# First attention layer of a two-layer kernel: who rounds q and k, how scores are loaded, and a new order of four queues

## The chip, the cores and the metric

The kernel runs on the 8 NeuronCores of one Trainium2 chip. Each core handles one sequence of the batch of 8, and all of them run the same program without talking to each other. The metric is the device time in microseconds (us) of the slowest core. A core has five engines with instruction queues of their own, each worked off in order: TensorE (PE), VectorE (DVE), ScalarE (ACT), GpSimd (POOL) and SyncE (SP, which starts DMAs here). They are tied together by semaphores only.

## The reference

The input x is (8, 512, 128). A layer of Stieltjes attention on the normalised x is added to x, and then six layers of local attention with a feed-forward part each. Only the first layer is touched by the change:

```
x = x + attn(layernorm(x))              # 16 heads of 8, causal, 512 tokens
s = Q K^T / sqrt(8)
lam = max(s) + 1
4 times:  d = max(lam - s, 1e-6)
          w = 1/d  (masked);  f = sum(w) - 1;  fp = -sum(w*w)
          lam = lam - f / fp            # one Newton step for each row
p = 1/(lam - s), normalised;  out = p V Wo^T
```

## The kernel before

The program has a first part, `stage1` (the Stieltjes attention), and a second part, `stage2` (the six layers). The second part is not changed, and it starts when the first has written its output, turned, into SBUF.

The 16 heads are worked in four quads of four heads. The queries and keys of a quad come out of TensorE as a bank of PSUM each (`queries`, `keys`; `psM`, `psO`). The score matmul wants them split in a high and a low part, in fp32r: VectorE writes the high part into `high` (L651) and then the low part into `qT` or `kT` (L653); both together are `split`. The scores of a quad are made in three parts that go by blocks of 128 tokens (`score.q.part`; L368 the product, L374 the mask). VectorE copies them from PSUM into `S` and keeps the row minima (`load`, L606), from which comes the first lambda (`first_lam`, L612).

A Newton step of one quad is an item: ScalarE takes 1/sqrt(S + lam) of each head into `W` (`root.i.h`, four instructions at L497), one of three engines squares it (`square.i.h`: ScalarE L503, GpSimd or VectorE L286), VectorE takes sum and sum of squares with bn_stats (`moments.i.h`, L617), and seven small VectorE instructions (L628 to L641) make the new lambda (`update.i`). There are 16 items of four heads each, in the order of quads 0 1 0 1 0 2 1 0 2 1 3 2 3 2 3 3. Item i uses half `i % 2` of W, so a root waits for the moments of two items before, and for the update of the same quad's last item.

After the fourth item of a quad, lambda is added to the queries (`split_lam`, L661 to L664 on VectorE; `turn_lam`, L438 on TensorE; `add_lam`, L668), the scores are made anew with lambda inside (`final.q.part`, L365), ScalarE takes the root from PSUM into `WF` (`rf`, L514 to L521), an engine squares it (`wf`: ScalarE L508, GpSimd or VectorE L292), and TensorE weighs the values (`weigh`, L422); `copy`, `turn` and `out` (L528, L430, L673, L676) finish the quad.

The order on each engine is written out by hand in four tables, `PE_STEPS`, `ACT_STEPS`, `POOL_STEPS` and `DVE_STEPS`, worked off by `run`; a name in a table is the step, the numbers are quad and part, or item and head. `square_due` finds from the tables which engine has a square. The engines' waits are in the steps' functions:

```python
def square(engine, unit, i, h):
    unit.wait_ge(s_root, i * QUAD + h + 1)
    w = W[:, i % WRING, h, :]
    engine.tensor_tensor(w, w, w, ALU.mult).then_inc(square_due(i, h)[0], 1)
```

## Time and profile before

| | us |
|---|---|
| median of 3 runs | 679.77 (679.12 to 680.22) |
| the profiled execution's own time | 683.29 |
| its span on the slowest core (core 1) | 681.3 |
| spans of the 8 cores | 670.5 to 681.3 |
| first part, from the span's start to the second part's first instruction on core 1 | 231.36 |

The profile is one execution, on its slowest core, which is core 1. Busy shares over the whole span are PE 76%, DVE 75%, ACT 70%, POOL 50%, but they mix two programs: in the first part TensorE waits most of the time, in the second it is busy nine tenths and more. Times below are from the start of the span. A group of instructions "x4" is four of them in a row, and its duration is from the start of the first to the end of the last. Neighbours on one engine can overlap by about 0.1 us, so that a sum of durations is a little more than the time they take.

### The profile page before, as it was taken

How to read it: one execution, taken by the hardware profiler on the slowest of the kernel's cores; microseconds unless marked ns; L12 is line 12 of the kernel's file. 1: busy time of each engine (PE TensorE's matmuls, PEld its weight loads, DVE VectorE, ACT ScalarE, POOL GpSimd, SP SyncE). 2: the span in 40 equal slices, each digit the busy share in tenths (PEclk: the TensorE clock that was granted, in tenths of full speed). 3: DMA queues.
4: the chain of work that ended last, by engine and by line, in shares of the span. 5: the costliest groups of instructions: out<-in, count | busy, mean ns of one | idle time of the engine just before them, and what ended most of it. 6: DMA issues, size and time to landing. Idle time of an engine off the chain costs nothing.

```text
span 681.3 us, 19378 instructions; the slowest of 8 cores (670.5 to 681.3 us)
## 1 busy us (share of the span) xinstructions
PE 520.7 (76%) x7888; PEld 359.6 (53%) x7888; DVE 511.0 (75%) x1042; ACT 474.3 (70%) x768; POOL 339.5 (50%) x212
## 2 busy tenths in 40 slices
PE   2854401233357688999999999999999999999985
PEld 1422200111123446777777767686867676867663
DVE  3699999999982575778687777777786768776842
ACT  2259999999795354585868676867677676858552
POOL 1115968878720173727282827373636454545420
PEclk9999999975576587999999999999999999999996
DMA  8000000000000355443835293518361738072610
GB/s 225 33 1 1 0 0 1 0 0 1 0 1 0 78 123 146 96 118 99 216 87 127 61 243 95 130 33 222 113 159 32 179 111 193 18 172 70 146 44 15
DMA packets 37750, 57.71 MB, mean 85 GB/s; under 512 B 3808, under 2 KB 30944, under 8 KB 36384
## 3 DMA queue, kind: packets, MB, share of 16 engines
q1 hardware_dynamic: 37664, 56.49, 32.9%
q8 instruction: 63, 1.03, 0.6%
q14 instruction: 23, 0.19, 0.1%
HBM read 19.26 MB, written 0.26 MB: 29 GB/s over the span
## 4 chain that ended last, share of the span: by engine, by line
PE 49%; DMA 5%; DVE 3%; issue 3%; ACT 3%; SPq 2%; POOL 1%; POOLq 0%; DVEq 0%; ACTq 0%
PE pb L947 12%; PE pb L1010 7%; PE pb L963 6%; PE pb L1022 5%; PE pb L982 4%; DMA vr<-v 4%; PE pb L1044 3%; PE pb L956 3%; PE pb L992 2%; PE pb L1027 2%; PE pb L1062 1%; SPq L878 1%; PE pb L1035 1%; PE pb L973 1%; DMA qkn<-nf 1%
## 5 line engine op out<-in xcount | busy, mean ns | idle before, releaser
L286 POOL TENSOR_TENSOR W<-W 128x1280 f32<-128x1280 f32 x47 | 108.0, 2319 | 77.3 <-ACT W L497 77.3
L1285 DVE TENSOR_TENSOR m<-pb,tab 128x1024 f32<-128x1024 f32 x96 | 111.9, 1217 | 25.0 <-ACT sq L1118 24.3
L497 ACT ACTIVATE W<-S,lam 128x512 f32<-128x512 f32 (+3 forms) x256 | 118.5, 549 | 17.0 <-DVE lam L612 16.0
L1252 POOL TENSOR_TENSOR pr<-pr,rsum 128x512 f32<-128x512 f32 x48 | 49.5, 1042 | 160.0 <-DVE rsum L1332 160.0
L1246 POOL TENSOR_TENSOR m<-m 128x1024 f32<-128x1024 f32 x48 | 112.2, 2357 | 0.0
L617 DVE BATCH_NORM_STATS2 stats<-W 128x6 f32<-128x512 f32 (+3 forms) x256 | 103.4, 477 | 1.0 <-ACT W L503 0.7
L1304 DVE SCALAR_TENSOR_TENSOR nf<-pb,m 128x1024 f32<-128x1024 f32 x48 | 58.7, 1222 | 42.0 <-POOL m L1246 16.4
L1240 POOL TENSOR_TENSOR sqs<-sq 128x512 f32<-128x512 f32 x48 | 61.1, 1274 | 41.5 <-ACT sq L1118 41.4
L1118 ACT ACTIVATE sq<-pb 128x1024 f32<-128x1024 f32 x48 | 49.3, 1027 | 31.0 <-PE pb L947 31.0
L1123 ACT ACTIVATE pb<-pb,cst 128x512 f32<-128x512 f32 x48 | 31.7, 661 | 39.7 <-PE pb L963 39.7
L982 PEld LDWEIGHTS pb<-qkn 64*32 64x32 f32 x3072 | 45.1, 107 | 25.0 <-issue 25.0
L1010 PE MATMUL pb<-pT,vr 64*64 64x32 f32 x1536 | 49.9, 223 | 5.2 <-DMA vr<-v 3.4
L982 PE MATMUL pb<-qkn 64*32 64x64 f32 x3072 | 52.8, 218 | 0.0
L1010 PEld LDWEIGHTS pb<-pT,vr 64*64 64x64 f32 x1536 | 43.6, 136 | 15.7 <-issue 8.4
L963 PE MATMUL pb<-sqs,ones 128*128 128x512 f32 x96 | 49.7, 621 | 2.4 <-POOL sqs L1240 2.4
L947 PE MATMUL pb<-xs,wqkv_sb 128*128 128x256 f32 x192 | 50.0, 408 | 1.4 <-PEq L159 1.2
L1010 PE MATMUL pb<-pT,v 64*64 64x32 f32 x1536 | 49.6, 221 | 0.9 <-issue 0.9
L368 PE MATMUL psD<-kT,qT 26*128 26x512 f32 (+3 forms) x64 | 17.3, 586 | 42.3 <-DVE S L606 34.9
L1327 DVE TENSOR_REDUCE sums<-pr 128x8 f32<-128x512 f32 x48 | 32.5, 678 | 20.8 <-ACT pr L1156 20.2
L947 PE MATMUL pb<-xs,wqkv_odd 128*128 128x256 f32 x192 | 46.0, 382 | 0.0
L947 PEld LDWEIGHTS pb<-xs,wqkv_sb 128*128 128x128 f32 x192 | 38.4, 205 | 12.9 <-issue 7.8
L1010 PEld LDWEIGHTS pb<-pT,v 64*64 64x64 f32 x1536 | 44.1, 137 | 0.7 <-issue 0.5
(143 smaller groups left out, 1059.8 us busy)
## 6 DMA issues: line engine op xcount, KB each, us to landing
...
```

Source lines behind the costliest of these rows:

```text
L286: engine.tensor_tensor(w, w, w, ALU.mult).then_inc(square_due(i, h)[0], 1)
L497: ins = nc.scalar.activation(W[:, i % WRING, h, c], S[:, q % SRING, h, c], ACT.Abs_reciprocal_sqrt, bias=lam[:, q, m:m + 1])
L617: ins = nc.vector.bn_stats(out=stats[:, i % 2, h * NBLK + u, :], in_=W[:, i % WRING, h, UOFF[u]:UOFF[u] + UNIT[u]])
L947: mm = pe.matmul(o[:, to * CT:(to + 1) * CT], wqkv[layer(n) % 2][:, g, i * P:(i + 1) * P], xs[layer(n) % 2][:, tokens(n)], start=True, sto ...
L963: pe.matmul(o, ones4[:, :], sqs[:, g % 2, :], start=True, stop=True)\
L982: mm = pe.matmul(o[c:c + 32, w:w + 2 * WIN], qkn[r:r + DH2, g, hh, 0, first + WIN:first + 2 * WIN], qkn[r:r + DH2, g, hh, 1, first:first + ...
L1010: mm = pe.matmul(o[c:c + DH2, w:w + WIN], src[r:r + 64, k, head * DH2:(head + 1) * DH2], pT[r:r + 64, g % 2, q:q + WIN], start=True, stop= ...
L1240: nc.gpsimd.tensor_tensor(sqs[:, g % 2, :], sq[:, g % 2, 0, :], sq[:, g % 2, 1, :], ALU.add)\
L1246: nc.gpsimd.tensor_tensor(m1[:, g % 2, :, :], m1[:, g % 2, :, :], m2[:, g % 2, ::-1, :], ALU.add)\
L1252: nc.gpsimd.tensor_tensor(x, x, rsum[:, g % 2, :].unsqueeze(2).broadcast_to([P, 8, 2 * WIN]), ALU.mult)\
L1285: nc.vector.tensor_tensor(out[:, g % 2, :, :].rearrange("p b n -> p (b n)"), bank(f"qk{g}"), tab[:, n % 2, kind, :, :, :].rearrange("p b a ...
L1304: nc.vector.scalar_tensor_tensor(out=nf[:, g % 2, :, :], in0=bank(f"norm{g}").unsqueeze(1).broadcast_to([P, 2, 2 * CT]), scalar=1e12, in1= ...
```

## The change

Five things change, all of them in the first part.

- The high halves of q and k are steps of their own (`high`, `low`), and `high` may be on ScalarE (`high_act`, an Identity activation that reads PSUM). Six of the eight are on ScalarE: all but those of the keys of quads 0 and 1. The low halves stay on VectorE. The signal `s_high` becomes one for q and one for k.
- `score.q.part` becomes `score.q.part.half`, and `load` becomes `load.q.part.half`: TensorE makes and VectorE loads the scores of two heads in a step, so that other steps can stand between. `first_lam` is a step of its own (`lam0`), and waits for all three parts.
- The identity matrix has a signal of its own (`ident_in`), and TensorE turns the normalised x (`turn_h`) ahead of its waits for the other constants, the masks and `cleared`.
- The four tables are new. Of the squares, ScalarE has 9 (before 16), GpSimd 54 (47), VectorE 1 (1). Of the twelve `wf`, ScalarE has 7 (8), GpSimd 4 (2), VectorE 1 (2).
- The updates of lambda, and the rings of S and W, are as before.

TensorE at the start of the first part, before: turn_h (L316), queries.0 (L321), keys.0 (L325), then the first scores (L368, L374) and values.0 (L330).

```order
L316 MATMUL psM<-ident,hin 128x128 x4
L321 MATMUL psM<-hT,wqk 128x512
L325 MATMUL psO<-hTs,wqk 128x512
L368 MATMUL psD<-kT,qT 128x512 x2
L374 MATMUL psD<-cmaskb,identb 128x128 x2
L368 MATMUL psD<-kT,qT 128x512 x2
L374 MATMUL psD<-cmaskb,identb 128x128 x2
L330 MATMUL psM<-wvo,hT 128x32 x4
```

The same place on TensorE in the changed kernel, where L330 is turn_h, L339 keys, L335 queries, L385 and L391 the scores, L344 the values:

```order
L330 MATMUL psM<-ident,hin 128x128 x4
L339 MATMUL psO<-hTs,wqk 128x512
L335 MATMUL psM<-hT,wqk 128x512
L339 MATMUL psO<-hTs,wqk 128x512
L385 MATMUL psD<-kT,qT 128x512 x2
L391 MATMUL psD<-cmaskb,identb 128x128 x2
L385 MATMUL psD<-kT,qT 128x512 x2
L391 MATMUL psD<-cmaskb,identb 128x128 x2
L344 MATMUL psM<-wvo,hT 128x32 x4
```

The keys of quad 0 are now ahead of its queries, and the keys of quad 1 stand between them and the first scores.

VectorE around the update of item 14 and the start of item 15, the last one, before: moments (L617), the update (L628 to L641), then wf.2.0 (L292), square.15.1 (L286), and a moments.

```order
L668 TENSOR_TENSOR qT<-qT,psM 128x512
L617 BN_STATS stats<-W 128x6 x12
L628 TENSOR_TENSOR psX<-stats,psX 128x16x2
L630 TENSOR_TENSOR psX<-psX,stats 128x16x2
L632 TENSOR_TENSOR psX<-psX,stats 128x16x2
L634 TENSOR_REDUCE psX<-psX 128x32
L636 RECIPROCAL inv<-psX 128x16
L638 SCALAR_TENSOR_TENSOR psX<-psX,inv 128x16
L641 TENSOR_TENSOR lam<-lam,psX 128x16
L292 TENSOR_TENSOR WF<-WF 128x4x512
L286 TENSOR_TENSOR W<-W 128x1280
L617 BN_STATS stats<-W 128x6 x4
```

The same place on VectorE in the changed kernel: add.2 (L689), moments (L640), update.14 (L651 to L664), wf.1.1 (L306), square.15.0 (L300).

```order
L689 TENSOR_TENSOR qT<-qT,psM 128x512
L640 BN_STATS stats<-W 128x6 x8
L651 TENSOR_TENSOR psX<-stats,psX 128x16x2
L653 TENSOR_TENSOR psX<-psX,stats 128x16x2
L655 TENSOR_TENSOR psX<-psX,stats 128x16x2
L657 TENSOR_REDUCE psX<-psX 128x32
L659 RECIPROCAL inv<-psX 128x16
L661 SCALAR_TENSOR_TENSOR psX<-psX,inv 128x16
L664 TENSOR_TENSOR lam<-lam,psX 128x16
L306 TENSOR_TENSOR WF<-WF 128x4x512
L300 TENSOR_TENSOR W<-W 128x1280
L640 BN_STATS stats<-W 128x6 x8
```

add.2 stands one moments later (two follow it, not three), the wf of VectorE is another quad's part, and its square is that of head 0.

GpSimd's squares and wf in the changed kernel, all that it has in the first part after its memsets: squares (L300), wf.0.0, wf.1.0 and wf.2.0 (L306, 4x512) and wf.2.2 (4x256).

```order
L300 TENSOR_TENSOR W<-W 128x1280 x37
L306 TENSOR_TENSOR WF<-WF 128x4x512
L300 TENSOR_TENSOR W<-W 128x1280 x12
L306 TENSOR_TENSOR WF<-WF 128x4x512
L300 TENSOR_TENSOR W<-W 128x1280 x2
L306 TENSOR_TENSOR WF<-WF 128x4x512
L300 TENSOR_TENSOR W<-W 128x1280 x3
L306 TENSOR_TENSOR WF<-WF 128x4x256
```

Before, it was 45 squares, wf.1.1, wf.1.2 and two squares. Now wf.2.0 stands ahead of its three squares of item 15.

The diff, with the tables cut to a line each:

```diff
--- before.py
+++ after.py
@@ -48,44 +48,48 @@
-    queries.0 keys.0 score.0.0 values.0 score.0.1 keys.1 score.0.2 queries.1 values.1 score.1.0 keys.2 score.1.1
+    keys.0 queries.0 keys.1 score.0.0.0 score.0.0.1 values.0 score.0.1.0 queries.1 score.0.1.1 score.0.2.0
...
@@ -214,6 +218,7 @@
         smin = psX[:, 9 * NU:10 * NU]
 
         xin_in = sem("xin_in")
+        ident_in = sem("ident_in")
         const_in = sem("const_in")
         masks = sem("masks")
         cleared = sem("cleared")
@@ -223,7 +228,7 @@
         s_df = [sem(f"s_df{i}") for i in range(3)]
         s_k = sem("s_k")
         s_kout = sem("s_kout")
-        s_high = sem("s_high")
+        s_high = [sem(f"s_high{i}") for i in range(2)]
         s_lamh = sem("s_lamh")
         s_half = sem("s_half")
         s_halff = sem("s_halff")
@@ -280,6 +285,15 @@
                 name, *numbers = step.split(".")
                 what[name](*(int(n) for n in numbers))
 
+        def high_ready(unit, q, which):
+
+            if which == 0:
+                unit.wait_ge(s_m, M[f"q{q}"] + 1)
+                due(unit, s_mout, M[f"q{q - 1}"] + 1 if q else 0)
+            else:
+                unit.wait_ge(s_k, q + 1)
+                due(unit, s_kout, q)
+
         def square(engine, unit, i, h):
             unit.wait_ge(s_root, i * QUAD + h + 1)
             w = W[:, i % WRING, h, :]
@@ -294,7 +308,7 @@
         @block.sync
         def _(sp):
             sp.dma_start(xin[:, :, :], t["x"].rearrange("(k p) d -> p k d", p=P)).then_inc(xin_in, 16)
-            sp.dma_start(ident[:, :], t["consts"][:, C_ID:C_ID + P]).then_inc(const_in, 16)
+            sp.dma_start(ident[:, :], t["consts"][:, C_ID:C_ID + P]).then_inc(ident_in, 16)
             sp.dma_start(wqk[:, :, :, :], t["w1qk"]).then_inc(const_in, 16)
             sp.dma_start(fixed[:, :], t["consts"][:, C_KR:C_WM]).then_inc(const_in, 16)
             sp.dma_start(cmask[:, 0, :], t["consts"][:, C_CM:C_CM + P]).then_inc(const_in, 16)
@@ -347,10 +361,13 @@
                             due(pe, s_rf[other], q + (other < part))
 
             def final_score(q, part):
-                score(q, part, True)
-
-            def score(q, part, final=False):
-                take_scores(q, part, final)
+                score(q, part, None)
+
+            def score(q, part, half):
+
+                final = half is None
+                if final or half == 0:
+                    take_scores(q, part, final)
                 if part == 0 and final:
                     pe.wait_ge(s_mout, M[f"lam{q}"] + 1)
                 elif part == 0:
@@ -376,16 +393,13 @@
                                      start=False, stop=True, skip_group_check=True)
 
                 if part < 2 and not final:
-                    for i in range(2):
-                        if (part, i) == (1, 1):
-                            pe.wait_ge(s_s[0], 2 * (q + 1))
-                        for u in PARTS[part]:
-                            for h in (2 * i, 2 * i + 1):
-                                unit(h, u)
-                        for h in (2 * i, 2 * i + 1):
-                            mm = mask(h, 3, 1) if part == 0 else mask(h, 2, 2)
-                        if i == 0:
-                            mm.then_inc(s_d[part], 1)
+                    if (part, half) == (1, 1):
+                        pe.wait_ge(s_s[0], 2 * (q + 1))
+                    for u in PARTS[part]:
+                        for h in (2 * half, 2 * half + 1):
+                            unit(h, u)
+                    for h in (2 * half, 2 * half + 1):
+                        mm = mask(h, 3, 1) if part == 0 else mask(h, 2, 2)
                 elif part < 2:
                     for u in PARTS[part]:
                         for h in range(QUAD):
@@ -398,7 +412,7 @@
                             mm = mask(h, 0, 1)
                 else:
 
-                    for i in range(2):
+                    for i in (0, 1) if final else (half,):
                         if i == 1:
                             pe.wait_ge(s_halff if final else s_half, q + 1)
                         unit(i, 1)
@@ -407,6 +421,8 @@
                         mm = mask(2 + i, 1, 1)
                         if i == 0:
                             mm.then_inc(s_halff if final else s_half, 1)
+                    if not final and half == 0:
+                        return
                 mm.then_inc((s_df if final else s_d)[part], 1)
 
             def weigh(q, part):
@@ -438,10 +454,11 @@
                     mm = pe.transpose(psM[:, u * P:(u + 1) * P], lam_rows[:, u, :], ident[:, :])
                 mm.then_inc(s_m, 1)
 
-            pe.wait_ge(const_in, 96)
+            pe.wait_ge(ident_in, 16)
+            turn_h()
+            pe.wait_ge(const_in, 80)
             pe.wait_ge(masks, 2)
             pe.wait_ge(cleared, 1)
-            turn_h()
             pe.wait_ge(s_mout, M["turn_h"] + 1)
             run(PE_STEPS, queries=queries, keys=keys, values=values, score=score, final=final_score, lam=turn_lam, weigh=weigh,
                 turn=turn_quad)
@@ -483,6 +500,11 @@
                 nc.scalar.copy(vals[:, :, q * QUAD:(q + 1) * QUAD, 0:DH1],
                                psM[:, 0:P].rearrange("p (k h d) -> p k h d", k=NBLK, h=QUAD)).then_inc(s_mout, 1)
 
+            def high_act(q, which):
+                high_ready(act, q, which)
+                nc.scalar.activation(high[:, which, :], (psM, psO)[which][:, :], ACT.Identity,
+                                     bias=ones_row if which else zero[:, 0:1]).then_inc(s_high[which], 1)
+
             def root(i, h):
                 q, p = ITEMS[i]
                 if h == 0:
@@ -534,7 +556,7 @@
             filled("turn_h")
             nc.scalar.copy(hT[:, :], psM[:, :])
             nc.scalar.activation(hTs[:, :], psM[:, :], ACT.Copy, scale=-SCALE1).then_inc(s_mout, 1)
-            run(ACT_STEPS, values=values, root=root, square=square_act, rf=root_final, wf=weights_act, copy=quad_copy)
+            run(ACT_STEPS, high=high_act, values=values, root=root, square=square_act, rf=root_final, wf=weights_act, copy=quad_copy)
             filled("turn_attn")
             nc.scalar.copy(attnT[:, :], psM[:, :]).then_inc(s_mout, 1)
             rstd(1)
@@ -608,7 +630,8 @@
                 ins.then_inc(s_s[part], 1)
 
             def first_lam(q):
-                dve.wait_ge(s_s[2], 2 * (q + 1))
+                for s in s_s:
+                    dve.wait_ge(s, 2 * (q + 1))
                 nc.vector.tensor_scalar(lam[:, q, :], smin, -1.0, 1.0, ALU.mult, ALU.add).then_inc(s_lam0, 1)
 
             def moments(i, h):
@@ -640,18 +663,16 @@
                 dve.wait_ge(s_up, before + 6)
                 nc.vector.tensor_tensor(l, l, delta, ALU.add).then_inc(s_up, 1)
 
-            def split(q, which):
-
-                src, dst = ((psM, qT), (psO, kT))[which]
-                if which == 0:
-                    dve.wait_ge(s_m, M[f"q{q}"] + 1)
-                else:
-                    dve.wait_ge(s_k, q + 1)
-                due(dve, (s_mout, s_kout)[which], (M[f"q{q - 1}"] + 1, q)[which] if q else 0)
-                nc.vector.tensor_scalar(high[:, which, :], src[:, :], ones_row if which else 0.0, None, ALU.add)                    .then_inc(s_high, 1)
-                dve.wait_ge(s_high, 2 * q + which + 1)
-                nc.vector.scalar_tensor_tensor(out=dst[:, q, :], in0=high[:, which, :], scalar=sign_row[which],
-                                               in1=src[:, :], op0=ALU.mult, op1=ALU.add).then_inc((s_mout, s_kout)[which], 1)
+            def high_part(q, which):
+                high_ready(dve, q, which)
+                nc.vector.tensor_scalar(high[:, which, :], (psM, psO)[which][:, :], ones_row if which else 0.0, None, ALU.add)\
+                    .then_inc(s_high[which], 1)
+
+            def low_part(q, which):
+                dve.wait_ge(s_high[which], q + 1)
+                nc.vector.scalar_tensor_tensor(out=(qT, kT)[which][:, q, :], in0=high[:, which, :], scalar=sign_row[which],
+                                               in1=(psM, psO)[which][:, :], op0=ALU.mult, op1=ALU.add)\
+                    .then_inc((s_mout, s_kout)[which], 1)
 
             def split_lam(q):
 
@@ -682,24 +703,15 @@
             ln_stats(0, xin)
             ln_refine(0)
             ln_half(0, xin, hin)
-            dve.wait_ge(const_in, 96)
+            dve.wait_ge(ident_in, 16)
+            dve.wait_ge(const_in, 80)
             nc.vector.tensor_copy(hcount, fixed[:, 1:1 + 2 * NU].rearrange("p (c t) -> p c t", t=2))
             nc.vector.tensor_copy(identb[:, :], ident[:, :]).then_inc(masks, 1)
             for a in range(2):
                 ins = nc.vector.tensor_copy(cmaskb[:, :, a, :], cmask[:, :, :])
             ins.then_inc(masks, 1)
             dve.wait_ge(masks, 2)
-            def split_both(q):
-                split(q, 0)
-                split(q, 1)
-
-            def load(q, part):
-                scores_in(q, part, 0)
-                scores_in(q, part, 1)
-                if part == 2:
-                    first_lam(q)
-
-            run(DVE_STEPS, split=split_both, load=load, square=lambda i, h: square(nc.vector, dve, i, h), moments=moments,
+            run(DVE_STEPS, high=high_part, low=low_part, load=scores_in, lam0=first_lam, square=lambda i, h: square(nc.vector, dve, i, h), moments=moments,
                 update=update, split_lam=split_lam, add=add_lam, wf=lambda q, part: weights(nc.vector, dve, q, part),
                 out=quad_out)
             dve.wait_ge(s_m, M["out"] + 1)
```

## Rows read from the trace of the kernel before

**Rows 1.** Two stretches: PE, PEld, DVE, ACT, POOL busy; clock, DMA share, GB/s.

```profile
29.76:48.06 18.30, 11.97 (x40) 5.74 (x40) 16.50 (x54) 9.95 (x20) 4.64 (x2) 1.00 0.00 0
48.06:205.00 156.94, 50.67 (x280) 24.40 (x280) 150.39 (x445) 150.79 (x276) 108.85 (x47) 0.83 0.00 1
```

**Rows 2.** Who waited for whom until 232 us: total, times, longest.

```profile
ACT W L497 <- DVE lam L612: 16.0, 2, 8.3
```

**Rows 3.** Groups by line until 232 us: busy, mean ns, idle before and releaser.

```profile
L286 POOL TENSOR_TENSOR W<-W 128x1280 f32<-128x1280 f32 x47 | 108.0, 2319 | 77.3 <-ACT W L497 77.3
L503 ACT ACTIVATE W<-W 128x1280 f32<-128x1280 f32 x16 | 20.1, 1261 | 0.1
L653 DVE SCALAR_TENSOR_TENSOR kT<-high,fixed,psO 128x512 fp32r<-128x512 f32 x4 | 3.0, 748 | 0.1
```

**Rows 4.** Timeline of the start: start, duration, instruction, idle time before and releaser.

```profile
7.56 0.88 ACT L477 ACTIVATE hin<-xin,var 128x128 f32<-128x128 f32 x2 [1.02 <-DVE var L584]
9.58 0.49 DVE L689 CAST cmaskb<-cmask 128x256 bf16<-128x256 f32 x2
10.17 1.08 PE L316 MATMUL psM<-ident,hin 128*128 128x128 f32 x4 [10.17 <-DVE cmaskb L689]
12.52 2.04 PE L321 MATMUL psM<-hT,wqk 128*128 128x512 f32 x2 [1.27 <-ACT hTs L536]
14.36 1.91 PE L325 MATMUL psO<-hTs,wqk 128*128 128x512 f32 x2
17.99 0.80 PE L368 MATMUL psD<-kT,qT 26*128 26x512 f32 x2 [1.72 <-DVE kT L653]
29.55 0.17 DVE L612 TENSOR_SCALAR lam<-psX 128x16 f32<-128x16 f32 x1
```

**Rows 5.** The same timeline on core 3: its first lambda.

```profile
28.00 0.17 DVE L612 TENSOR_SCALAR lam<-psX 128x16 f32<-128x16 f32 x1
```

**Rows 6.** Timeline of core 1, the second quad: first scores, first load, first root.

```profile
33.06 0.79 PE L368 MATMUL psD<-kT,qT 26*128 26x512 f32 x2
34.31 0.69 DVE L606 TENSOR_SCALAR_CACHE_REDUCE S<-psD 128x512 f32<-128x512 f32 x1 [1.70 <-PE psD L374]
48.06 1.92 ACT L497 ACTIVATE W<-S,lam 128x512 f32<-128x512 f32 x4 [8.32 <-DVE lam L612]
```

**Rows 7.** Timeline of GpSimd and VectorE together, items 13 to 15.

```profile
173.26 4.60 POOL L286 TENSOR_TENSOR W<-W 128x1280 f32<-128x1280 f32 x2 [0.65 <-ACT W L497]
176.38 1.51 DVE L661 CAST lam_high<-lam 128x16 fp32r<-128x16 f32 x1
177.82 3.60 POOL L292 TENSOR_TENSOR WF<-WF 128x2048 f32<-128x2048 f32 x1
177.92 3.53 DVE L663 COPY lam_rows<-lam_high 128x16 f32<-128x16 f32 x1
190.27 2.28 DVE L292 TENSOR_TENSOR WF<-WF 128x2048 f32<-128x2048 f32 x1
192.39 2.34 POOL L286 TENSOR_TENSOR W<-W 128x1280 f32<-128x1280 f32 x1 [4.63 <-ACT W L497]
194.16 1.92 DVE L286 TENSOR_TENSOR W<-W 128x1280 f32<-128x1280 f32 x1 [1.60 <-ACT W L497]
```

**Rows 8.** Timeline of the last two updates, and what follows on ScalarE.

```profile
190.18 0.17 DVE L641 TENSOR_TENSOR lam<-lam,psX 128x16 f32<-128x16 f32 x1
196.00 1.66 DVE L617 BATCH_NORM_STATS2 stats<-W 128x6 f32<-128x512 f32 x4
203.13 0.20 DVE L628 TENSOR_TENSOR psX<-stats,psX 128x32 f32<-128x32 f32 x1
204.61 0.17 DVE L641 TENSOR_TENSOR lam<-lam,psX 128x16 f32<-128x16 f32 x1
208.91 1.97 ACT L514 ACTIVATE WF<-psD,zero 128x2048 f32<-128x2048 f32 x1 [0.71 <-PE psD L374]
212.13 0.69 ACT L516 ACTIVATE WF<-psD,zero 128x512 f32<-128x512 f32 x1 [1.26 <-PE psD L374]
```

66 lines of the change are left out of this document (35 added, 31 removed).

## The prediction

> **What bounds the kernel now.** I read the list of cores first, then the busy time by stretches, the waits, the groups by line, and last the timeline where the engines stand. The second part takes 450 of the 681 us and is not touched, so it is carried over as it is; what counts is when the first part ends, 231.36 on core 1. In the stretch from 48.06 to 205 two engines are nearly full: VectorE is busy 150.39 of 156.94 us, ScalarE 150.79, GpSimd only 108.85 [rows 1]. In front of that stretch ScalarE stands for 16.0 us in two waits for a first lambda, L612 [rows 2]: 7.6 us before the first quad's and 8.3 before the second's. The reader is to see that the second wait is ScalarE's alone. In the same 18.3 us VectorE is busy 16.50 [rows 1], because it loads scores then. So a cut in ScalarE's wait is worth nothing by itself: the time is set by VectorE's queue, and I make the sum there.
>
> **The start.** The normalised x is ready when L477 ends, 7.56 + 0.88 = 8.44, but TensorE turns it only at 10.17, when the masks are cast (L689) [rows 4]. With the identity's own signal it turns at about 8.5, a gain of 1.65 on everything up to hTs. The masks, done at 10.07, are still ahead of the first keys, now due at 12.52 - 1.65 = 10.87, so the gain is whole. It would be 0 if the identity landed late; it is the second DMA issued, and the last of the constants has landed when L689 runs.
>
> From there: matmuls of q and k are 1.84 apart (14.36 less 12.52), and the first high half starts 2.1 after its matmul. keys.0 10.87, queries.0 12.71, and keys.1 waits for the low half of the keys (13.0 + 2 x 0.75 [rows 3] = 14.5), so it runs from 14.6 to 16.45. The scores, ready by their operands at 16.15, start at 16.45 instead of 17.99 [rows 4]: 1.5 gained. Between the two halves of part 1 VectorE now has high and low of the second keys (1.5), which fill a stretch where it stood, but low.1.0 is also ahead of load.0.1.1, and waits until queries.1 (TensorE, 21.6 to 23.6) has gone through ScalarE's high.1.0 (24.25): 1.1 us of standing, with the rest of the first quad's loads queued behind. Step by step with the durations of the loads I come to a first lambda at 28.45 instead of 29.72 [rows 4], **1.3 gained**. On core 3 the same code had its first lambda at 28.00 [rows 5], 1.7 before core 1's, so this stretch can differ by that much between executions; I keep 1 us each way for it.
>
> **The second quad.** Its q and k are split before the first lambda, so TensorE makes its scores from 28.45 instead of 33.06 [rows 6]. Its first lambda comes at about 40 instead of 48, and ScalarE's wait of 8.3 shrinks to under 1. As said, this pays only as far as VectorE has less to do.
>
> **VectorE from the first lambda to the end of update.14.** Before, this took 190.35 - 29.72 = 160.6 us [rows 4, 8]. Out of it go:
> - splits: 12 instructions of 0.75 before (L651 and L653 of quads 1 to 3), 4 low halves after, 8 x 0.73 = 5.8;
> - the wait of 1.7 for the second quad's scores [rows 6]; a new one of 1.15 takes its place (28.45 to 29.6);
> - the three small instructions of split_lam: they cost 5 us beyond their own 0.5 for quad 2 (below), and I take 0.5 less for all four together after.
>
> 160.6 - 5.8 - 1.7 + 1.15 - 0.5 = 153.75. So update.14 ends at 28.45 + 153.75 = 182.2 instead of 190.35, **8.15 gained**. This needs the other two engines to keep up. ScalarE loses 7 squares of 1.26 [rows 3] and one wf, and gets four high halves of about 0.6 in this stretch: 9 us less work in all. GpSimd gets 7 squares of 2.32 [rows 3] and two wf more: 54 x 2.32 + 3 x 3.60 + 1.9 = 138 us. It can begin at about 37 (the first two squares are ScalarE's) and ends at about 195, so it is 85 to 90% full. Laying the squares of each item beside the moments that want them, with a root each 1.85, a moments each 1.6 and an update 1.6 [rows 6, 8], I find each square done before its moments; the smallest margins are 1.2 us, at items 1 and 13. If a margin is gone, VectorE stands for the difference, once per place, 1 to 2 us.
>
> **VectorE and GpSimd in each other's way.** Rows 7 show it. L663, a copy of 16 elements in a row, took 3.53 us; it ended when GpSimd's L292 ended (177.82 + 3.60). L661 ended with GpSimd's square (173.26 + 4.60 = 177.86). VectorE's square L286 took 1.92 us from 194.16, though its wf of 2048 elements took 2.28, which makes 1.43 for 1280; GpSimd's square ended at 194.73, and 1.35 later VectorE's did. So a VectorE instruction of these kinds stands while GpSimd works, and then runs. The moments, which overlap GpSimd's squares all the time, don't.
>
> The Trainium skill has the rule in SBUF — State Buffer, Who interferes with whom: the port pair that VectorE and GpSimd share is an exclusive lock, and a VectorE instruction with two SBUF inputs, or in a 2-port mode, contends for it with a GpSimd instruction that reads SBUF. By that rule the changed order meets the lock at one more place than the rows before do, the next paragraph's; without the rule the time would be the first rival's. The trace agrees, with the 3.53 of L663.
>
> **From update.14 to the end.** In the changed order add.2 is two moments and the update ahead of the end of update.14: it ends at 177.4. final.2.0 and rf.2.0 follow (1.35, an estimate from the 0.80 of two score matmuls [rows 4] with the masks behind, and 1.97 [rows 8]), so that wf.2.0, now GpSimd's, runs from 180.8 to 184.4 (3.60 [rows 7]). VectorE comes to its wf.1.1 (two SBUF inputs) at 182.2, in the middle of it. It stands 2.2 us, and runs 184.4 to 186.7. GpSimd's square.15.1, ready at 185.9, then stands for VectorE, and square.15.0 of VectorE comes between as well (1.4): GpSimd's three squares run from 188.1 to 195.0. The last moments and update end 195.0 + 3.2 = 198.2. Before it was 204.78 [rows 8]: **6.6 gained**. split_lam.3 then meets GpSimd's wf.2.2: root.15.3 ends at 192.4, rf.2.1, wf.2.1 and rf.2.2 take 5.1 by the rate of L514, wf.2.2 1.9, to 199.4. That is 1.2 lost, 5.4 left. Last, wf.3.0 moves from VectorE to ScalarE. Before, ScalarE had a wait of 1.26 ahead of L516 at 212.13; now L514's end at 210.88 plus 1.9 makes 212.75: 0.6 lost. Sum: **4.8 gained**.
>
> 683.29 - 4.8 = 678.5 for the profiled execution, which is 3.5 above the median of the runs; the gain is one of fixed durations, so I take it off the median: 679.77 - 4.8 = **675.0**.
>
> **Rivals.**
> 1. *The lock isn't met at item 15.* update.14 or wf.2.0 falls elsewhere, by 2 us or more, or VectorE's wf passes. Then update.15 ends at about 196.0, split_lam.3 ends before wf.2.2 starts, and with the 0.6 of the tail the gain is 8.3: 671.5. For it: a sum over 150 us can be off by 2. Against it: add.2 sets both wf.2.0 (3.3 after it) and wf.1.1 (4.8 after it), so they move together.
> 2. *The margins fail here and there.* GpSimd takes square.3.1 ahead of 3.0 and 8.0 ahead of 7.2 and stands for 2 us at each; it is dense, and split_lam.0 and 1 meet one square each (before, only that of quad 2 met much). Two stalls of 1.5 cost 3: 678.
> 3. *The work saved is no bound.* VectorE gives its freed time back, waiting for squares that GpSimd does in 2.32 where ScalarE took 1.26: 7 x 1.06 = 7.4 lost of 8.1, and only the start's 1.3 is left less the tail's 0.6: about 679.5, no change.
> 4. *Slower.* GpSimd has no gap left around items 10 to 15, and each of the three instructions of split_lam.0, 1 and 2 finds a new square begun, since GpSimd takes the pair back in between, as at 177.82 [rows 7]. Nine stalls of up to 2.3, less the two that were there, are up to 15 us; it decides from the third new one on (6.9 over the 4.8 gained). At four: 675.0 + 9.2 = 684.
> 5. *The start gains nothing*, because the identity lands late: 1.3 less, 676.3. This is within the forecast's own range.
>
> **How the numbers follow.** Forecast 0.50 (own range 673.2 to 676.8), rival 1 0.22, rival 2 0.13, rival 3 0.08, rival 4 0.07. This kernel's runs tell 0.2%, 1.4 us, from no change. Faster by more: the first three, 0.85; within: rival 3, 0.08; slower: rival 4, 0.07. The range goes from a little under rival 1 (one us more from the start) to rival 2 with a margin: 670.5 to 679.
>
> **What would show it.** TensorE's first matmul at 8.5, first scores at about 16.5, first lambda at 28 to 29, the second quad's first root near 40. update.14 ends near 182. wf.1.1 on VectorE has a duration of 4 us and more and ends 2.3 after GpSimd's wf.2.0; the last update ends near 198; the first part ends 4.8 earlier, at 226.5. I am wrong if VectorE has waits for GpSimd's squares of over 3 us in all before item 14, if wf.1.1 takes 2.3, or if the second part's 450 changes.

## The result, and the profile after

| | before | after |
|---|---|---|
| median of 14 runs each, us | 680.09 (677.24 to 699.14) | 678.13 (675.08 to 742.0) |
| ratio of undisturbed runs | | 0.9955 (0.9937 to 0.9973) |
| the profiled execution's own time | 683.29 | 676.92 |
| spans of the 8 cores | 670.5 to 681.3 | 666.8 to 674.1 |

In some executions of either kernel cores of one die run longer, at a lower clock; the ratio leaves these out, the medians don't. So the change makes the kernel faster by 0.45%, 3.1 us (1.8 to 4.3 by the interval). 675.0 was forecast, 4.8 gained, and the ratio puts the new kernel at about 676.7 against the 679.77 of before. That is inside the forecast's own range of 673.2 to 676.8, at its edge, and the 4.8 lie just outside the interval of the gain.

To see where the time went, the first part is cut at five events, each read from the timeline of all 8 cores and averaged over them: the end of the first quad's first lambda (L612 before, L635 after), the end of the last instruction of update.14 and of update.15 (L641, L664), the start of rf.3.0 (L514, L536), and the second part's first instruction. In us:

| | first lambda | from it to update.14 | to update.15 | to rf.3.0 | to the end | first part ends |
|---|---|---|---|---|---|---|
| before | 29.12 | 160.52 | 14.42 | 4.08 | 22.62 | 230.75 |
| forecast of the gain | 1.3 | 6.9 | −1.6 | −1.2 | −0.6 | 4.8 |
| after | 26.03 | 152.90 | 16.66 | 5.83 | 24.00 | 225.43 |
| gained | 3.1 | 7.6 | −2.2 | −1.75 | −1.4 | 5.3 |

Below, the lines of the new kernel are those of the slowest core, core 5, where nothing else is said. The start, in the timeline (start, duration, engine, line, output and inputs, idle time before and who ended it):

```profile
7.79 1.09 PE L330 MATMUL psM<-ident,hin 128*128 128x128 f32 x4 [7.79 <-ACT hin L494]
...
15.28 0.50 PE L385 MATMUL psD<-kT,qT 26*128 26x512 f32 x2 [0.26 <-DVE qT L673]
18.16 1.02 PE L335 MATMUL psM<-hT,wqk 128*128 128x512 f32 x2
21.53 0.75 DVE L673 SCALAR_TENSOR_TENSOR qT<-high,fixed,psM 128x512 fp32r<-128x512 f32 x1
25.49 0.18 DVE L635 TENSOR_SCALAR lam<-psX 128x16 f32<-128x16 f32 x1
...
37.40 10.96 ACT L519 ACTIVATE W<-S,lam 128x512 f32<-128x512 f32 x24 [0.38 <-DVE lam L635]
```

The turning of x waits for ScalarE's normalised x alone, not for VectorE's masks as in [rows 4]. The second quad's first root starts at 37.40, and waited 0.38 us; it was 48.06 and 8.32 in [rows 6]. The middle stretch, with the columns of [rows 1], the busy times of PE, PEld, DVE, ACT and POOL, clock, DMA share and GB/s:

```profile
37.40:195.40 158.00, 52.51 (x272) 25.66 (x276) 153.83 (x449) 141.20 (x269) 132.68 (x56) 0.50 0.00 1
```

And VectorE's one wait between the first lambda and the end of update.14 (total, times, longest):

```profile
DVE S L628 <- PE psD L391: 1.0, 1, 1.0
```

VectorE is now busy 153.83 of 158.00 us, ScalarE is down to 141.20 from 150.79 of 156.94, and GpSimd is up from 108.85 to 132.68. No wait for a square stands in VectorE's list; in the kernel before it has one of 0.7, for a square of ScalarE's (L503), beside the 1.7 for scores. Then the places where VectorE and GpSimd meet, in the timeline, which answer to [rows 7, 8]:

```profile
139.48 1.71 DVE L682 CAST lam_high<-lam 128x16 fp32r<-128x16 f32 x1
...
166.09 1.03 DVE L682 CAST lam_high<-lam 128x16 fp32r<-128x16 f32 x1
167.15 2.25 DVE L684 COPY lam_rows<-lam_high 128x16 f32<-128x16 f32 x1
...
177.35 3.60 POOL L306 TENSOR_TENSOR WF<-WF 128x2048 f32<-128x2048 f32 x1 [7.99 <-ACT WF L536]
178.40 0.17 DVE L664 TENSOR_TENSOR lam<-lam,psX 128x16 f32<-128x16 f32 x1
178.49 4.61 DVE L306 TENSOR_TENSOR WF<-WF 128x2048 f32<-128x2048 f32 x1
182.40 8.67 POOL L300 TENSOR_TENSOR W<-W 128x1280 f32<-128x1280 f32 x3 [1.46 <-ACT W L519]
183.02 3.60 DVE L300 TENSOR_TENSOR W<-W 128x1280 f32<-128x1280 f32 x1
...
195.05 0.17 DVE L664 TENSOR_TENSOR lam<-lam,psX 128x16 f32<-128x16 f32 x1
195.50 1.89 POOL L306 TENSOR_TENSOR WF<-WF 128x1024 f32<-128x1024 f32 x1 [4.42 <-ACT WF L543]
195.55 1.89 DVE L685 TENSOR_TENSOR lam_rows<-lam,lam_high 128x16 f32<-128x16 f32 x1
...
201.05 1.97 ACT L536 ACTIVATE WF<-psD,zero 128x2048 f32<-128x2048 f32 x1 [0.71 <-PE psD L391]
```

and VectorE's groups by line from 26 us to update.14 (busy, mean ns, idle before):

```profile
L682 DVE CAST lam_high<-lam 128x16 fp32r<-128x16 f32 x3 | 2.9, 964 | 0.0
L684 DVE COPY lam_rows<-lam_high 128x16 f32<-128x16 f32 x3 | 2.6, 875 | 0.1
```

The lock at wf.1.1 is there as forecast. VectorE's wf takes 4.61 us where it took 2.28 in [rows 7], since GpSimd's wf.2.0 holds on until 177.35 + 3.60 = 180.95; it ends 2.15 after that, at 183.10. But VectorE's next instruction, square.15.0, takes 3.60 too: GpSimd's square.15.1, the first of the three from 182.40, got in ahead of it. GpSimd pays as well: these three squares take 8.67 us, 1.7 more than three of the 2.32 of a square alone. And the last two instructions, at 195.50 and 195.55, last the same 1.89: a subtraction of 16 elements in a row waits for GpSimd's whole wf.2.2.

### The profile page after: what moved, and what is told of

The parts are those of the page before. It is cut to its first block, busy times and chain, and to the rows that moved or that the text cites. A ratio compares the mean times of both kernels' runs of the same rounds, so it can differ in the third digit from the quotient of the medians.

```text
span 673.8 us, 19387 instructions; the slowest of 8 cores (666.8 to 674.1 us)
## 1 busy us (share of the span) xinstructions
PE 516.5 (77%) x7888; PEld 358.4 (53%) x7888; DVE 509.5 (76%) x1035; ACT 468.8 (70%) x766; POOL 363.9 (54%) x221
## 3 DMA queue, kind: packets, MB, share of 16 engines
q8 instruction: 63, 1.03, 0.6%
## 4 chain that ended last, share of the span: by engine, by line
PE 48%; DMA 9%; SPq 2%; DVE 2%; issue 2%; ACT 1%; POOL 1%; POOLq 0%; DVEq 0%; ACTq 0%
PE pb L959 13%; PE pb L1022 7%; PE pb L975 5%; DMA vr<-v 5%; PE pb L1034 5%; PE pb L994 4%; PE pb L968 4%; PE pb L1056 3%; DMA qkn<-nf 3%; PE pb L1004 3%; PE pb L1039 2%; SPq L890 1%; PE pb L1074 1%; PE pb L1047 1%; PE pb L985 1%
## 5 line engine op out<-in xcount | busy, mean ns | idle before, releaser
L300 POOL TENSOR_TENSOR W<-W 128x1280 f32<-128x1280 f32 x54 | 125.4, 2352 | 43.7 <-ACT W L519 43.6
L640 DVE BATCH_NORM_STATS2 stats<-W 128x6 f32<-128x512 f32 (+3 forms) x256 | 103.3, 478 | 0.0
L385 PE MATMUL psD<-kT,qT 26*128 26x512 f32 (+3 forms) x64 | 15.7, 533 | 57.0 <-DVE S L628 32.2
```

Source lines behind the costliest of these rows:

```text
L640: ins = nc.vector.bn_stats(out=stats[:, i % 2, h * NBLK + u, :], in_=W[:, i % WRING, h, UOFF[u]:UOFF[u] + UNIT[u]])
```

## The experiments

The theory: VectorE's queue sets the first part, so that what is taken from it is gained; what the change loses, it loses in the lock between VectorE and GpSimd, at split_lam and at wf.1.1. The rivals: the gain comes from ScalarE's shorter waits; it comes from the start alone; the lock's places cost nothing that counts. All runs are edits of the new kernel but for three, which are said to be of the kernel before. The table has the stages as above, averaged over 8 cores, for all of them.

| | first lambda | to update.14 | to update.15 | to rf.3.0 | to the end | ends | time as a ratio to before |
|---|---|---|---|---|---|---|---|
| before, again | 29.19 | 160.45 | 14.42 | 4.13 | 22.72 | 230.92 | one run |
| after | 26.03 | 152.90 | 16.66 | 5.83 | 24.00 | 225.43 | 0.9955 (0.9937 to 0.9973) |
| wf.1.1 to GpSimd | 26.13 | 156.41 | 14.12 | 5.19 | 23.88 | 225.72 | 0.9937 (0.9912 to 0.9961) |
| identity late | 28.09 | 152.93 | 16.66 | 5.83 | 24.00 | 227.51 | 0.9978 (0.9959 to 0.9996) |
| high halves on VectorE | 26.93 | 155.99 | 16.66 | 4.84 | 23.97 | 228.39 | 0.9975 (0.9955 to 0.9994) |
| VectorE 6 us later at the end | 26.31 | 152.92 | 16.47 | 5.83 | 29.66 | 231.20 | 1.0026 (1.0007 to 1.0046) |
| lam_high in PSUM | 26.55 | 148.42 | 16.47 | 4.21 | 24.01 | 219.65 | 0.9872 (0.9847 to 0.9897) |
| both cures | 26.35 | 148.43 | 14.11 | 4.12 | 23.76 | 216.77 | 0.9839 (0.9816 to 0.9863) |
| squares back to ScalarE | 26.53 | 151.36 | 16.60 | 5.83 | 23.96 | 224.27 | 0.9926 (0.9907 to 0.9945) |
| cures and squares | 26.31 | 150.01 | 14.57 | 4.12 | 24.16 | 219.17 | 0.9856 (0.9834 to 0.9878) |
| before, lam_high in PSUM | 29.15 | 156.27 | 14.42 | 3.69 | 22.94 | 226.48 | no interval |
| the same, again | 28.80 | 156.28 | 14.42 | 3.84 | 22.67 | 226.00 | 0.9949 (0.9913 to 0.9986) |

**The lock at item 15 taken away.** wf.1.1 is given to GpSimd, which stands for 7.99 us there.

```diff
-POOL_STEPS: ... square.14.2 wf.2.0 ...
+POOL_STEPS: ... square.14.2 wf.1.1 wf.2.0 ...
-DVE_STEPS:  ... update.14 wf.1.1 square.15.0 ...
+DVE_STEPS:  ... update.14 square.15.0 ...
```

> The changed kernel with one step moved: wf.1.1 goes from VectorE (behind update.14) to GpSimd (behind square.14.2, where GpSimd stood for 8.0 us). Theory (the lock): in the changed kernel update.14 to update.15 took 16.7 us instead of 14.4, because VectorE's wf.1.1 (4.61 us instead of 2.28) stood behind GpSimd's wf.2.0 and then VectorE's square behind GpSimd's. With the step gone, update.15 comes 2.5 to 4 us earlier after update.14 (12.7 to 14.2 us), and the time falls by as much: ratio to the kernel before 0.990 to 0.992. Rival (TensorE and copy.1 set the end of item 15, or the last square of GpSimd does): root.15.3 stays where it was, the stretch stays at 16 us or more, and the ratio stays at 0.9955.

From update.14 on it did as the theory says: 14.12 instead of 16.66, with square.15.0 at 1.75. But 3.5 us were lost before, and the ratio of 0.990 to 0.992 wasn't reached (0.9937). The timeline of that kernel:

```profile
169.99 3.65 DVE L685 TENSOR_TENSOR lam_rows<-lam,lam_high 128x16 f32<-128x16 f32 x1
170.00 3.60 POOL L306 TENSOR_TENSOR WF<-WF 128x2048 f32<-128x2048 f32 x1
184.70 1.75 DVE L300 TENSOR_TENSOR W<-W 128x1280 f32<-128x1280 f32 x1 [1.99 <-ACT W L519]
```

GpSimd's wf.1.1 now starts at 170.00, in the middle of VectorE's split_lam.2, and the subtraction L685, 0.18 us elsewhere, lasts 3.65. The lock was moved, not removed: the first part ends where it did (225.72 and 225.43), and the two ratios overlap.

**The identity's signal put back.** `turn_h()` stands behind the waits for the masks again.

```diff
 pe.wait_ge(ident_in, 16)
-turn_h()
 ...                       # waits for the other constants and the masks
+turn_h()
```

> The changed kernel with TensorE's turn_h behind all waits again (identity, constants, masks, cleared), everything else as changed. Theory: the identity's own signal is worth the time from the normalised x to the masks, so the first lambda comes 1.4 to 2 us later than in the changed kernel (25.9 on the mean of the cores), near 27.5, and the rest of its 3.1 us gain is from the new order of the start and from TensorE at its upper clock level there. The time rises by the same 1.5 to 2 us (ratio 0.998). Rival: TensorE comes to its upper level only because it now starts earlier and goes on without a gap; then the first lambda falls back to 28.5 or later, 2.6 or more.

The first lambda is 2.06 later and all that follows is the same to 0.03 us. So that one edit is worth 2.06 us of first part (1.65 forecast), and by the ratios 0.0023 of the time, 1.6 us. The intervals of the two ratios overlap; the stages tell them apart, not the times. And with it undone the first lambda, at 28.09, is still 1.0 ahead of before's 29.12. Of this, 0.35 comes with the turn itself, which ran at 10.10 in this execution and at 10.45 in the one of before, averaged over the cores.

**The high halves back on VectorE.** Six `high.q.w` leave ACT_STEPS, and stand ahead of their `low.q.w` in DVE_STEPS.

> The changed kernel with all eight high halves on VectorE, each directly ahead of its low half, everything else as changed. Theory (VectorE's queue is the bound): four of the six come between the first lambda and update.14 and lengthen that stretch by 4 x 0.73 = 2.9 us (153.1 to 156), the two in the start add 0.5 to 1.5 us to the first lambda; the time rises by 3.5 to 4.5 us, ratio about 1.001. Rival (GpSimd's squares are the bound by now, VectorE has slack): the stretch stays within 1 us of 153 and the time rises by under 1.5 us.

The first lambda is 0.9 later, and the stretch to update.14 3.1 longer, by four more instructions of 0.7 each on VectorE (2.9 forecast). ScalarE has less to do, and it gains nothing. VectorE's queue is what counts, and the rival of ScalarE's waits falls. From update.15 to rf.3.0 it is 1.0 shorter: on core 1 the last instruction of split_lam.3 has ended at 200.62, just before GpSimd's wf.2.2 starts at 200.67. So the first part ends 3.0 later, and the ratio, 0.9975, is 0.0020 higher (1.4 us) where 3.5 to 4.5 us were expected; as in the run before, it is the stages that show the effect, and the two intervals overlap.

**Six microseconds more at the end.** Eight copies of a bank on VectorE ahead of the addition that makes x1, one behind the other.

```diff
+for i in range(8):
+    due(dve, s_delay, i)
+    nc.vector.tensor_scalar(high[:, 0, :], psM[:, :], 0.0, None, ALU.add).then_inc(s_delay, 1)
```

> The changed kernel with eight needless VectorE instructions of 0.7 us each, one after the other, ahead of the addition that ends the first attention (5.6 us more in the first part, nothing else). It asks where the rest of the gain is: the first part got 5.3 us shorter on the mean of the cores in the profiled execution, and the time 3.1 (1.8 to 4.3). Theory (a microsecond of the first part is one of the time, the rest is scatter between executions of the second part): the time rises by 5 to 6 us over the changed kernel, ratio to before 1.003 to 1.005. Rival (the second part starts earlier and gives part of it back, by transfers or by TensorE's clock at its start): the time rises by 3 to 4 us, ratio near 1.000.

The first part ends 5.8 later and the ratio is 0.0071 higher, 4.8 us (0.0027 either way, if the two intervals are independent). That is a little under the forecast of 5 to 6. So a microsecond of the first part is worth nearly one of the time, as far as the interval can tell.

**lam_high in PSUM.** The three small instructions of split_lam have all their operands in SBUF: a cast of lam to `lam_high`, a copy of `lam_high`, and a subtraction of the two. `lam_high`, which all three touch, is put into a free piece of PSUM.

```diff
-lam_high = sb("lam_high", [P, NU], F32R)
+lam_high = psX[:, 10 * NU:11 * NU].bitcast(F32R)
```

> The changed kernel with lam_high kept in PSUM (16 free columns of psX) and not in SBUF, everything else as changed. The three small instructions of split_lam then have at most one SBUF input and one in PSUM. Theory (the lock on the SBUF ports that VectorE and GpSimd share): they no longer stand while GpSimd squares, so the waits seen on core 5 of the changed kernel go: 1.55 us at quad 1 (the cast took 1.71), 0.9 + 2.1 at quad 2 (1.03 and 2.25), 1.7 at quad 3 (the subtraction took 1.89). First lambda to update.14 falls from 152.9 to 148.5 to 149.5, update.15 to rf.3.0 from 5.8 to 4.2; wf.1.1 still stands behind wf.2.0 (16.7 us from update.14 to update.15). Time 5 to 6 us less than the changed kernel, ratio to before 0.987 to 0.989. Rival (the small instructions wait for something else of GpSimd's, such as its semaphores, or GpSimd's squares are the bound by now): the durations stay, or the stretch stays at 152 to 153 and VectorE waits for squares in its place; ratio 0.9955.

All small instructions of split_lam now take 0.16 to 0.19, beside GpSimd's work too; core 3, with the square that runs on GpSimd during the first of them:

```profile
139.73 2.32 POOL L300 TENSOR_TENSOR W<-W 128x1280 f32<-128x1280 f32 x1 [1.10 <-ACT W L519]
140.38 0.17 DVE L682 CAST psX<-lam 128x16 fp32r<-128x16 f32 x1
165.66 0.18 DVE L684 COPY lam_rows<-psX 128x16 f32<-128x16 f32 x1
173.78 3.60 POOL L306 TENSOR_TENSOR WF<-WF 128x2048 f32<-128x2048 f32 x1 [4.45 <-ACT WF L536]
174.91 4.61 DVE L306 TENSOR_TENSOR WF<-WF 128x2048 f32<-128x2048 f32 x1
...
191.99 0.18 DVE L685 TENSOR_TENSOR lam_rows<-lam,psX 128x16 f32<-128x16 f32 x1
```

The stretch is 4.5 shorter, which is what the groups of the new kernel give: 2.9 + 2.6 us for six instructions that take 0.18 each alone. 1.6 more are gained at split_lam.3. wf.1.1, whose two operands stayed in SBUF, stands as before: 4.61 once more here, and 4.1 on cores 4, 6 and 7. So it is the place of the operand that counts, and the rival (semaphores, or GpSimd's squares as the bound) falls.

**Both cures.** lam_high in PSUM, wf.1.1 on GpSimd behind square.14.2, and wf.2.2 on ScalarE behind rf.2.2.

> The changed kernel with lam_high in PSUM, wf.1.1 on GpSimd behind square.14.2 (out of the way of VectorE's queue), and wf.2.2 on ScalarE in place of GpSimd. In the run that moved wf.1.1 alone, the 2.5 us gained after update.14 had been lost before it: split_lam.2's subtraction took 3.65 us, behind the wf on GpSimd. Theory (lock): with lam_high in PSUM this loss can't come, so both gains stand: first lambda to update.14 148.5 to 149.5, update.14 to update.15 14.0 to 14.3, update.15 to rf.3.0 4.1 to 4.4. First part 8 us shorter than the changed kernel's, near 217.5, time 7 to 8.5 us less: ratio to before 0.983 to 0.986. Rival (TensorE's weigh and copy.1, or GpSimd's squares, take the place of the waits): not more than 5 us less, ratio 0.988 or more.

The three stretches come out at the forecast, 148.43 (0.1 under it), 14.11 and 4.12; on core 0:

```profile
177.24 1.75 DVE L300 TENSOR_TENSOR W<-W 128x1280 f32<-128x1280 f32 x1 [1.98 <-ACT W L519]
189.21 0.17 DVE L664 TENSOR_TENSOR lam<-lam,psX 128x16 f32<-128x16 f32 x1
189.72 0.17 DVE L685 TENSOR_TENSOR lam_rows<-lam,psX 128x16 f32<-128x16 f32 x1
```

With 0.9839 (0.9816 to 0.9863) this is the best of all kernels here, 10.9 us under before and 7.9 under the change itself (0.9839 against 0.9955). The first experiment's edit, worth nothing alone, is worth 2.4 at wf.1.1 now (16.47 to 14.11) that split_lam can't be met.

**Seven squares back to ScalarE**, behind their roots (1.2, 4.3, 5.2, 9.2, 10.3, 12.3, 13.2), in the new kernel and in the one with both cures. The second also gives wf.3.0 back to VectorE.

> The changed kernel with seven squares (1.2, 4.3, 5.2, 9.2, 10.3, 12.3, 13.2) back from GpSimd to ScalarE, each right behind its root, everything else as changed. Theory (VectorE's queue is the bound from the first lambda to update.14, both others only keep up): first lambda to update.14 stays within 1.5 us of 152.9, and the time within 1.5 us of the changed kernel's: taking squares off ScalarE was no part of the gain. Where it differs, it is by the lock: other squares stand beside split_lam. Rival (ScalarE was a bound as well, as its 150.8 busy of 157 us suggested): seven times 1.2 us of ScalarE come back, the stretch grows by 4 us or more, ratio 1.001 or more.

1.5 us are gained in the stretch, and 0.0029 in the ratio, 2.0 us; both are a little over the 1.5 that the theory allowed. ScalarE was no bound. It is the lock again: of quad 1's split_lam the cast, 1.71 in the new kernel, is down to 0.17, while quad 2's copy stays; core 7:

```profile
140.24 0.17 DVE L682 CAST lam_high<-lam 128x16 fp32r<-128x16 f32 x1
166.09 2.24 DVE L684 COPY lam_rows<-lam_high 128x16 f32<-128x16 f32 x1
```

> The kernel of e6 (lam_high in PSUM, wf.1.1 on GpSimd, wf.2.2 on ScalarE) with two more edits that show in different stretches: the seven squares of e7 back on ScalarE, and wf.3.0 back on VectorE as in the kernel before. In e7 the seven squares took 1.5 us off the stretch from the first lambda to update.14. Theory: all of that was one wait at the lock (the cast of quad 1 fell from 1.71 to 0.17 us, since GpSimd was idle there), so with lam_high in PSUM the squares are worth nothing: the stretch stays at 148.4, plus or minus 0.5. Rival: GpSimd was a bound as well, and the stretch falls again, to 147 or less. For wf.3.0, theory: rf.3.0 to the end of the first part falls by 0.6 us, from 23.8 to 23.2; TensorE's lower clock level there stays. Ratio to before 0.982 to 0.984.

Here theory and result part. The squares should have made ±0.5, and cost 1.6 (150.01 against 148.43). The busy times of PE, PEld, DVE, ACT and POOL on core 1 over the same stretch; with both cures:

```profile
26.00:178.00 152.00, 55.63 (x276) 27.47 (x276) 144.88 (x466) 142.23 (x275) 130.85 (x55) 0.51 0.00 1
```

and with the squares as well, first the same row, then three lines of its timeline:

```profile
26.00:178.00 152.00, 54.28 (x256) 26.66 (x260) 144.12 (x465) 148.80 (x280) 113.65 (x48) 0.50 0.00 1
```

```profile
197.14 2.29 DVE L306 TENSOR_TENSOR WF<-WF 128x2048 f32<-128x2048 f32 x1 [0.73 <-ACT WF L536]
199.58 1.94 PE L438 MATMUL psO<-WF,vals 128*32 128x512 f32 x8 [1.31 <-DVE WF L306]
203.41 1.11 ACT L543 ACTIVATE WF<-psD,zero 128x1024 f32<-128x1024 f32 x1 [0.98 <-PE psD L391]
```

ScalarE is busy 148.80 of 152.0 then, more than VectorE. The list of waits on that core has part of the 1.6: VectorE now stands twice for squares of GpSimd's, 0.9 in all, and 0.2 for a high half of ScalarE's, which it doesn't with both cures alone. GpSimd had itself stood for a root of ScalarE's ahead of both squares, 2.1 and 0.4 us. So for 1.1 of the 1.6 it is ScalarE that is late; the other 0.5 stays open. So the squares that the change takes from ScalarE pay once the locks are gone; while the locks stood, they cost, because they met split_lam. And wf.3.0 on VectorE doesn't shorten the end (24.16 against 23.76), where 0.6 less was expected. This doesn't restore the end of the kernel before, though: the new `PE_STEPS` have weigh.3.0 ahead of final.3.2, and the old ones behind it. So here TensorE stands for VectorE's 2.29 us (1.31 at 199.58) before it can make the scores that ScalarE waits for at 203.41. The ratio, 0.9856, misses the 0.982 to 0.984 with both.

**The kernel before, with lam_high in PSUM**, twice, since the first comparison has too few runs for an interval (674.44 and 676.55 against 680.51, 680.99 and 681.05).

> The kernel before with one edit: lam_high in PSUM. Theory (lock): the waits of split_lam go there too, 0.5 us at quad 0 (cast 0.69) and 1.35 + 3.35 at quad 2 (1.51 and 3.53), so the first lambda to update.14 falls from 160.5 to 155.3, and the time by 4 to 5.5 us: ratio 0.992 to 0.994, as much as the whole change gave. Rival: at quad 2 ScalarE and TensorE were just as late (ScalarE then stood 4.1 us for final.1.2), so under 2 us come of it, ratio 0.997 or more.

> The same kernel as in e9 (the kernel before with lam_high in PSUM), for an interval, since most executions of that run were disturbed. In e9's profile the first part fell by 4.3 us, 4.2 of it between the first lambda and update.14. Theory (lock): again 226.5 at the end of the first part, and 4 to 5 us less in the time, ratio 0.992 to 0.994. Rival: the timed runs show under 2 us, ratio 0.997 or more, as something behind the first part gives it back.

The stretch to update.14 is 4.2 shorter (5.2 were expected), the first part 4.3 and 4.8, and the ratio 0.9949 (0.9913 to 0.9986), above the 0.992 to 0.994 of the theory but with them inside its interval. One operand moved, without any new order, is worth about as much as the whole change.

**The kernel before, once more**, to see how far one profile can be trusted.

> The kernel before, unchanged, for a second profile. In the first its mean span over the cores was 676.4 us, while 24 timed executions have 675.0, so its 5.3 us longer first part may be partly chance. Theory: the first lambda, which differed by 1.8 us between cores (28.0 to 29.8), comes 0.5 to 1 us earlier here, the stretches behind it are the same within 0.3 us, and the rest is the second part (445.6), which scatters by 1 to 2 us. Rival: the first part is the same within 0.3 us (230.75), and then the second part has become slower with the change.

All its stages repeat to 0.1 us, and its first part's end to 0.2. The first lambda didn't come earlier, so the 5.3 us are not chance, as the rival had it for the first part. The second part, from there to the end of the span, takes 445.64 us averaged over the cores against 445.63 in the first profile.

## Why the prediction came out right, and which steps missed

**What bounds the kernel.** VectorE's queue, as put: taking work from it gave the same back (7.6 gained for 6.9 forecast), returning 2.9 of it cost 3.1, and splits, the wait for scores and split_lam on VectorE (5.8 + 0.7 + 0.8) make 7.3 of the 7.6. The second quad's first lambda came at 37.7 instead of 47.4, and little is left for which ScalarE's shorter wait could be the reason. One term is missing in the forecast: VectorE's wait of 0.7 for a square of ScalarE's, which is gone, and which the surplus of 0.7 fits.

**The start: mis-sized, 3.1 for 1.3.** Two terms failed. The turn's 1.65 is 2.06 by its own experiment, averaged over the cores; I had read it on core 1 alone, where the normalised x waited 1.7 us for its turn; on the eight cores of the kernel before it waited 1.7 to 3.7, 2.7 on average. And low.1.0, on which I had VectorE stand for 1.1 us, found its operand ready: queries.1 ran at 18.16, not at 21.6. I had put it behind the values' matmuls and taken TensorE's durations at its lower level. The kernel before had them so, on core 5:

```profile
18.33 0.50 PE L368 MATMUL psD<-kT,qT 26*128 26x512 f32 x2 [1.72 <-DVE kT L653]
19.53 1.66 PE L330 MATMUL psM<-wvo,hT 128*128 128x32 f32 x8
23.50 1.91 PE L325 MATMUL psO<-hTs,wqk 128*128 128x512 f32 x2
```

and on the same core of the new kernel:

```profile
16.48 1.03 PE L344 MATMUL psM<-wvo,hT 128*128 128x32 f32 x8
17.50 0.50 PE L385 MATMUL psD<-kT,qT 26*128 26x384 f32 x4
```

The score pair takes 0.50 in both. Before, the values' and the next projection's matmuls take 1.66 and 1.91 us, after, 1.03 and 1.02 (L335 at 18.16, above), and the second ends at 19.2 instead of 25.4. From 19 to 26 us this core's granted clock is 0.55 before and 0.83 after, so a part of that stretch is at the upper level now. How much of the 1.0 that stays with the identity late is the clock and how much the new order of loads, no run separates.

**VectorE's stretch.** 7.6 for 6.9. The 5.8 of the splits and the waits for scores (1.7 before, 1.0 after, forecast 1.15) are right. At split_lam I took off 0.5 for all four together. The groups give 6.3 us for the six instructions L661 and L663 of quads 0 to 2 before, and 5.5 after, so 0.8. All of these 5.5 but 1.1 were the lock's. I had the cost in my hands, in [rows 7], and weighed it only as a difference between the two kernels; as a cost it was 4.4 us, nearly the forecast gain.

**The margins of GpSimd's squares.** VectorE waited for none. Rivals 2, 3 and 4 fall with it; rival 3 also with the high halves. Of what rivals 2 and 4 said of split_lam, a part came: the cast of quad 1 met a square, as it hadn't before (1.71 at 139.48), and two instructions of quad 2 did again, but for shorter.

**The lock at item 15.** Met, so rival 1 falls. wf.1.1 stood 2.33 for 2.2 forecast. The order behind it was mis-sized: I let VectorE's square.15.0 go ahead of GpSimd's square.15.1, and it was the other way round, 3.60 instead of 1.4. From update.14 to update.15 it took 16.66 where 16.0 was forecast: 2.2 lost instead of 1.6. The step rested on the Trainium skill, SBUF — State Buffer, Who interferes with whom: the shared port pair is an exclusive lock, for which a VectorE instruction with two SBUF inputs, or in a 2-port mode, contends with a GpSimd instruction that reads SBUF. The traces agree, with 4.61 against 2.28 for two SBUF inputs, and with 0.16 to 0.19 for the three instructions that have one operand in PSUM. The cast and the copy have a single SBUF input and stood all the same (1.71, 2.25) while their output was in SBUF too; that they were in a 2-port mode no run shows.

**split_lam.3 behind wf.2.2.** 1.75 for 1.2: the place is right, and VectorE met GpSimd's wf at its start (195.55 and 195.50), so it stood for the whole instead of a part.

**The end: mis-sized, by a term left out.** 1.4 for 0.6. ScalarE can start rf.3.1 (L516, L538) when TensorE has made its scores and, with wf.3.0 on ScalarE, when that is done too. On core 1 of the kernel before the eight score matmuls take 0.51 us:

```profile
210.98 0.51 PE L365 MATMUL psD<-qT,kT 26*128 26x384 f32 x8 [1.60 <-issue]
```

On core 2 of the new kernel they take the same, and ScalarE goes from wf.3.0 (L530) straight into rf.3.1:

```profile
201.34 1.97 ACT L536 ACTIVATE WF<-psD,zero 128x2048 f32<-128x2048 f32 x1 [0.71 <-PE psD L391]
203.34 1.91 ACT L530 ACTIVATE WF<-WF 128x2048 f32<-128x2048 f32 x1
203.41 0.51 PE L382 MATMUL psD<-qT,kT 26*128 26x384 f32 x8 [1.31 <-issue]
205.16 0.67 ACT L538 ACTIVATE WF<-psD,zero 128x512 f32<-128x512 f32 x1
```

rf.3.1 starts 3.82 after rf.3.0, against 3.22 in [rows 8] (212.13 less 208.91): the 0.6 of the forecast. On cores where these matmuls take 0.80 it starts 3.93 after it in either kernel, so there TensorE is as late as ScalarE. From rf.3.0 to the turning of hTs (L430, L446) it is 11.33 us before and 11.91 after, averaged over the cores: the same 0.6, though on the cores with the slow matmuls wf.3.0 isn't its reason, and what is stays open. The other 0.8, from there to the end of the first part (11.28 and 12.09), I had put at nothing, and it is TensorE. Two lines of the timeline of core 1 of the new kernel, and its row for 200 to 225 us (the clock is the third from the end):

```profile
213.49 1.11 PE L446 MATMUL psO<-ident,hTs 128*128 128x128 f32 x4 [0.71 <-ACT hTs L550]
215.37 1.09 PE L468 MATMUL psM<-ident,attn 128*128 128x128 f32 x4 [0.77 <-DVE attn L697]
```

```profile
200.00:225.00 25.00, 16.14 (x92) 8.45 (x88) 4.75 (x21) 13.19 (x14) 0.00 (x0) 0.50 0.00 0
```

and on core 2 of the same execution:

```profile
213.19 0.66 PE L446 MATMUL psO<-ident,hTs 128*128 128x128 f32 x4 [0.71 <-ACT hTs L550]
214.62 0.63 PE L468 MATMUL psM<-ident,attn 128*128 128x128 f32 x4 [0.77 <-DVE attn L697]
```

```profile
200.00:225.00 25.00, 14.55 (x89) 7.56 (x90) 5.56 (x22) 13.95 (x15) 0.52 (x7) 0.64 0.00 1
```

The two transposes near the end take 1.11 and 1.09 at a granted clock of 0.50, its lower level, and 0.66 and 0.63 where it reads 0.64; in the kernel before, on core 1, they took 0.66 and 0.63. That makes 0.9 us of this last stretch, and the longer durations are on seven of the eight cores of the new kernel and on one of before. Core 2's end is 23.14 us, against 24.12 on the others. The old order has such ends too: 24.12 on three of the sixteen cores in the two profiles of the kernel before with lam_high in PSUM. Why the new kernel is at the lower level there more often than the old one isn't settled.

**The sum and the time.** The parts missed by +1.8, +0.7, −0.6, −0.55 and −0.8, which nearly cancel: 5.3 for 4.8 forecast. So that the first part came out so close is luck in part, although what bounds it and where the locks stand was right. The time gained 3.1 (1.8 to 4.3), less than the first part. That gap is in other comparisons too: lam_high in PSUM gained 11.1 in the first part and 8.7 in time, both cures 14.0 and 10.9, and 6 us of delay cost 5.8 and 4.8. In the profiled executions the second part takes 446.3 us after and 445.6 before, averaged over the cores, and 443.5 to 446.3 in all the kernels, so it scatters by as much as the gap. A good part of the gap is between the mean core and the slowest one, which sets the time: in the timed runs the mean span over the cores fell by 10.5 us with lam_high in PSUM and by 13.1 with both cures, and the time by 8.7 and 10.9. I took a first part's gain one for one into the time. Why the slowest core gains less than the mean stays open.
